# Edge loop of a graph layer: rounds of four groups at fixed buffers, a semaphore per selection buffer

### What is the reference?

```python
def reference(x, src, dst, edge_weight, ...):
    xn = _layernorm(x)                                   # x: 6250 x 256
    # graph layer: 200000 edges, dst sorted and denser at low node numbers
    support = xn @ W_neighbor
    gathered = support[src] * edge_weight[:, None]
    gnn = xn @ W_self + segment_sum(gathered, dst, 6250) + bias
    # linear attention over all nodes: 8 heads of 64
    q, k, v = split(xn @ w_qkv.T); k, v = instance_norm(k), instance_norm(v)
    mix = (q @ (k.T @ v) / 6250) @ w_out.T + b_out      # k.T @ v per head
    x = x + gnn + mix
    # mixture of 8 experts, two per row, hidden width 1024
    return x + ffn(_layernorm(x), Wg, bg, W1, b1, W2, b2)
```

### What was edited?

Groups are taken in rounds of four, one round per turn of all four slots, so that slot, source columns and waits are fixed when the program is built. At the start of a round VectorE copies the round's 32 destination and 32 weight columns to a fixed place. Three stages of blocks differ in groups per turn: four in the first block, four and then two in the second, two in the other three; each block's end has a round of four, and what is left comes in a loop of rounds behind the blocks. Each selection buffer has a semaphore of its own, counted once per turn. TensorE waits for the gathered slot itself; GpSimd no longer passes a message on. The pairs of factors of a window column share one semaphore per buffer. ScalarE waits once for both of its first steps.

```diff
+STAGES = ((0, 1, ((0, 8, (4,)),)), (1, 2, ((0, 4, (4,)), (4, 8, (2, 2)))), (2, HEAVY, ((0, 8, (2, 2)),)))
+ROUNDS_HEAVY = sum((b1 - b0) * (sum((j1 - j0) // len(gs) for j0, j1, gs in parts) + 1) for b0, b1, parts in STAGES)
...
+        def rounds_of(eng, body, end):
+
+            first = 0
+            for b0, b1, parts in STAGES:
+                per_block = sum((j1 - j0) // len(gs) for j0, j1, gs in parts) + 1
+                with eng.Fori(b0, b1) as b:
+                    at = first - b0 * per_block
+                    for j0, j1, gs in parts:
+                        n = len(gs)
+                        with eng.Fori(j0 // n, j1 // n) as k:
+                            turns = [(g, k * n + u) if n > 1 else (g, k) for u, g in enumerate(gs)]
+                            body(b, turns, b * per_block + k + (at - j0 // n))
+                        at += (j1 - j0) // n
+                    end(b, b * per_block + at)
+                first += (b1 - b0) * per_block
...
-                def tell_landed(s, value):
-
-                    pool.wait_ge(gathered[s], value)
-                    pool.sem_inc(landed, 1)
-
                 def gather_round(i, later):
 
                     for s in range(RING):
                         if s == 1:
+                            if later:
+                                wait_apart(pool, (gathered[2], i * (16 * GT)), (gathered[3], i * (16 * GT)))
                             take_sources(within(pool.snap(r0 + i), 0, ROUNDS - 1), 1)
                         if s == 3:
+                            wait_apart(pool, (gathered[0], i * (16 * GT) + 16 * GT), (gathered[1], i * (16 * GT) + 16 * GT))
                             take_sources(within(pool.snap(r0 + i + 1), 0, ROUNDS), 0)
                         wait_apart(pool,
                                    (idx_ready, i * 2 + s // 2 + 1),
@@ -735,17 +756,12 @@
                                 out=G[:, s, t, :], out_offset=None, in_=support_d,
                                 in_offset=bass.IndirectOffsetOnAxis(ap=idxs[:, s * GT + t:s * GT + t + 1], axis=0),
                             ).then_inc(gathered[s], 16)
-                            if t == GT // 2 and s > 0:
-                                tell_landed(s - 1, i * (16 * GT) + 16 * GT)
-                            elif t == GT // 2 and later:
-                                tell_landed(RING - 1, i * (16 * GT))
 
                 take_sources(r0, 0)
                 gather_round(0, False)
                 rounds = within(pool.snap(pool.snap(ROUNDS - r0) & MASK), LIGHT_LEAST, ROUNDS)
                 with pool.Fori(1, rounds) as i:
                     gather_round(i, True)
-                tell_landed(RING - 1, rounds * (16 * GT))
...
-                def groups_from(i, n):
-                    g = within(dve.snap(r0 * RING + i), 0, GROUPS - n)
-                    return [(within(dve.snap(g + j), 0, GROUPS - 1), *rest) for j, rest in enumerate(groups_of(dve, g, n))]
-
-                def select_node(g, first, low0, end):
+                def groups_from(r):
+                    g = within(dve.snap(r0 * RING + r * RING), 0, GROUPS - RING)
+                    groups = groups_of(dve, g, RING)
+                    dve.wait_ge(ps_free, groups[0][0] + 1)
+                    nc.vector.tensor_copy(cols, dst_wts[:, :, bass.ds(g * GT, RING * GT)]).then_inc(cols_ready, 1)
+                    wait_apart(dve, (cols_ready, r + 1))
+                    return [(s, *group) for s, group in enumerate(groups)]
+
+                def select_node(s, first, low0, end):
                     with dve.Fori(first, end) as n:
                         b = within(dve.snap(n - first), 0, TILES - 1)
-                        dve.wait_ge(s_ready, n * GT + 1)
+                        sums = dve.snap(n + 1)
                         for t in range(GT):
-                            c = bass.ds(g * GT + t, 1)
-                            dve.wait_ge(s_used, n * GT + t + 1)
-                            nc.vector.tensor_scalar(S[:, t, :], nodes[:, bass.ds(b * P, P)], dstf[:, c], wts[:, c],
-                                                    ALU.is_equal, ALU.mult).then_inc(s_ready, 1)
+                            dve.wait_ge(s_used[t], sums)
+                            c = s * GT + t
+                            nc.vector.tensor_scalar(S[:, t, :], nodes[:, bass.ds(b * P, P)], cols[:, 0, c:c + 1], cols[:, 1, c:c + 1],
+                                                    ALU.is_equal, ALU.mult).then_inc(s_ready[t], 1)
                         add_sum(n + 1)
                         dve.reg_mov(low_before, within(dve.snap(b * P + low0), 0, NODES - 1))
 
@@ -897,15 +921,16 @@
                     at = within(dve.snap(place * WIDE + j * (TURNS * WIDE)), 0, P - WIDE)
                     places = nodes.rearrange("p (h d) -> p h d", d=P)[:, :, bass.ds(at, WIDE)]
                     with dve.Fori(pb, end) as kk:
+                        turn = dve.snap(kk + 1)
                         for t in range(UNROLL):
                             c = bass.ds(chunk(dve, kk, pb, f, t), 1)
-                            dve.wait_ge(lr_used[s], kk * UNROLL + t + 1)
+                            dve.wait_ge(lr_used[s][t], turn)
                             if t == UNROLL - 1:
                                 nc.vector.tensor_scalar(L[:, s * UNROLL + t, :], iota[:, :], nlo[:, c], 0.0,
-                                                        ALU.add, ALU.is_equal).then_inc(r_ready[s], 1)
+                                                        ALU.add, ALU.is_equal).then_inc(lr_ready[s][t], 1)
...
+                def body(b, turns, r):
+                    groups = iter(groups_from(r))
+                    for g, j in turns:
                         kt = b * KV_BLOCK + j
                         W = b * PER_BLOCK + j * PER_TURN
+                        select_node(*next(groups))
                         four = windows_of(dve, W)
+                        for q in range(PER_TURN):
+                            if q and q % (PER_TURN // g) == 0:
+                                select_node(*next(groups))
+                            select_place(j, *four[q])
+                            if q == 1:
+                                head_sums(kt)
                         normalise(kt)
+
...
-                def groups_from(i, n):
-                    g = within(pe.snap(r0 * RING + i), 0, GROUPS - n)
-                    return [(pe.snap(i + j), *rest) for j, rest in enumerate(ends_of(pe, g, n))]
-
-                def sum_group(i, first, end):
-                    wait_apart(pe, (landed, i + 1))
-                    slot = within(pe.snap(i & (RING - 1)), 0, RING - 1)
+                def groups_from(r):
+                    g = within(pe.snap(r0 * RING + r * RING), 0, GROUPS - RING)
+                    full = pe.snap(r * (16 * GT) + 16 * GT)
+                    return [(s, full, *group) for s, group in enumerate(ends_of(pe, g, RING))]
+
+                def sum_group(s, full, first, end):
                     with pe.Fori(first, end) as n:
-                        pe.wait_ge(ps_free, n + 1)
+                        sums = pe.snap(n + 1)
+                        pe.wait_ge(ps_free, sums)
                         bank = within(pe.snap(n & 1), 0, 1)
+                        pe.wait_ge(gathered[s], full)
                         for t in range(GT):
-                            pe.wait_ge(s_ready, n * GT + t + 2)
-                            nc.tensor.matmul(psBB[:, bank, 0:D], S[:, t, :],
-                                             G[:, bass.ds(slot, 1), t, :].rearrange("p a d -> p (a d)"),
-                                             start=(t == 0), stop=(t == GT - 1)).then_inc(s_used, 1)
+                            pe.wait_ge(s_ready[t], sums)
+                            nc.tensor.matmul(psBB[:, bank, 0:D], S[:, t, :], G[:, s, t, :],
+                                             start=(t == 0), stop=(t == GT - 1)).then_inc(s_used[t], 1)
                     used_mark = psBB[:, within(pe.snap(end & 1), 0, 1), D:D + 1]
                     pe.wait_ge(ps_free, end + 1)
                     nc.tensor.matmul(used_mark[0:1, :], zeros[:, 0:1], zeros[:, 0:1], start=True, stop=True).then_inc(group_used, 1)
@@ -1014,15 +1044,11 @@
                     pe.wait_ge(evicted, W + j + 1)
                     nc.tensor.matmul(mark[s], zeros[:, :], zeros[:, 0:1], start=True, stop=False)
                     with pe.Fori(pb, end) as kk:
+                        both = pe.snap(kk * 2 + 3)
                         for t in range(UNROLL):
-                            if t < UNROLL - 1:
-                                wait_apart(pe,
-                                           (l_ready[s], kk * (UNROLL - 1) + t + UNROLL),
-                                           (r_ready[s], kk * (UNROLL + 1) + t + 1))
-                            else:
-                                wait_apart(pe, (r_ready[s], kk * (UNROLL + 1) + UNROLL + 1))
```

(131 more changed lines are left out.)

33 lines of the change are left out of this document (17 added, 16 removed).

### Where does the old version spend its time?

One profiled execution on the slowest core, in us unless ns is written; L12 is line 12 of the kernel. 1 busy time (PEld: TensorE's weight loads), 2 busy tenths in 40 slices (PEclk: granted clock), 3 DMA queues, 4 the chain that ended last, 5 costly groups with the idle time before them and its releaser, 6 DMA issues. The chain is left out here.

```text
span 3264.5 us, 60169 instructions
## 1 busy us (share of the span) xinstructions
PE 2481.6 (76%) x11706; PEld 1948.4 (60%) x11707; DVE 1382.2 (42%) x3472; ACT 832.1 (25%) x2530; POOL 1487.7 (46%) x1636
## 2 busy tenths in 40 slices
PE   5567666767666877667666777767858999999998
PEld 4345455445444554445444555545657999999997
DVE  7555454434444344434444344443575222222222
ACT  3243232222222122211122122210124333333332
POOL 2433434443454455545555455654012555445554
PEclk8788877887787878888777877889979999999999
DMA  6411212421222422233222422335480222222222
GB/s 236 130 48 48 61 54 64 122 80 55 66 73 72 127 79 78 83 102 110 81 73 81 136 82 83 87 93 149 153 297 18 36 35 37 37 36 35 37 37 31
DMA packets 160166, 272.79 MB, mean 84 GB/s; under 512 B 29900, under 2 KB 115660, under 8 KB 159788
## 3 DMA queue, kind: packets, MB, share of 16 engines
q0 software_dynamic: 78480, 195.05, 22.7%
q1 hardware_dynamic: 81632, 77.16, 7.5%
HBM read 232.65 MB, written 39.45 MB: 83 GB/s over the span
## 5 line engine op out<-in xcount | busy, mean ns | idle before, releaser
L734 POOL DMA_INDIRECT big<-support_d,big x1088 | 1051.2, 966 | 1103.4 <-PE psBB L1010 679.8
L1005 PE MATMUL psBB<-big 128*128 (+1 forms) x2176 | 608.9, 432 | 176.5 <-issue 105.9
L1005 PEld LDWEIGHTS psBB<-big 128*128 128x128 f32 x2176 | 454.8, 218 | 318.4 <-issue 250.7
L906 DVE TENSOR_SCALAR R_<-big 128x196 f32 x768 | 345.6, 473 | 466.3 <-issue 244.1
L890 DVE TENSOR_SCALAR big<-big 128x128 f32 x1088 | 306.6, 356 | 400.4 <-issue 187.7
L1488 POOL DMA_INDIRECT out<-accs,sidx x104 | 234.5, 2255 | 295.4 <-DVE accs L1562 281.2
L1024 PE MATMUL psD<-R_,xn 128*128 128x196 f32 x840 | 243.5, 434 | 162.8 <-issue 78.5
L1024 PE MATMUL psE<-R_,xn 128*128 128x196 f32 x696 | 217.6, 460 | 121.0 <-issue 91.5
L1024 PEld LDWEIGHTS psD<-R_,xn 128*128 128x128 f32 x840 | 177.6, 244 | 200.9 <-issue 196.9
L1034 PE MATMUL psA<-big 128*128 128x512 f32 x392 | 234.2, 753 | 41.9 <-issue 41.9
L1024 PEld LDWEIGHTS psE<-R_,xn 128*128 128x128 f32 x696 | 158.9, 262 | 150.7 <-issue 147.8
(11 more groups left out here) (283 smaller groups left out, 2687.3 us busy)
## 6 DMA issues: line engine op xcount, KB each, us to landing
big<-support_d SPq DMA_DIRECT2D x140, 128.0 KB
big<-support_d,big POOLq DMA_INDIRECT x1088
big<-w POOLq DMA_DIRECT2D x16, 1024.0 KB, 13.2
sup_s_<-support_d SPq DMA_DIRECT2D x105, 128.0 KB
big<-xnT_d SPq DMA_DIRECT2D x98, 128.0 KB, 4.7
out<-accs SPq DMA_DIRECT2D x7, 896.0 KB, 10.9
accs<-x POOLq DMA_DIRECT2D x5, 896.0 KB, 9.5
xnT_d<-xT SPq DMA_DIRECT2D x25, 128.0 KB, 1.8
```

Source lines behind the costliest of these rows:

```text
L734: nc.gpsimd.indirect_dma_start(out=G[:, s, t, :], out_offset=None, in_=support_d, in_offset=bass.IndirectOffsetOnAxis(ap=idxs[:, s * GT + ...
L906: nc.vector.tensor_scalar(R[:, s * UNROLL + t, :].rearrange("p (h d) -> p h d", d=WIDE), places, key[:, c], wts[:, c], ALU.is_equal, ALU.m ...
L1005: nc.tensor.matmul(psBB[:, bank, 0:D], S[:, t, :], G[:, bass.ds(slot, 1), t, :].rearrange("p a d -> p (a d)"), start=(t == 0), stop=(t == ...
```

### What were the times without the change?

| | |
|---|---|
| median of 3 runs | 3258.37 us (3255.93 to 3269.03) |
| the profiled execution's own time | 3266.42 us |
| its span | 3264.5 us |
| TensorE matmul busy | 2481.6 us (76%) |
| VectorE busy | 1382.2 us (42%) |
| GpSimd busy | 1487.7 us (46%) |
| ScalarE busy | 832.1 us (25%) |
| light gathers (L734) | 1088, 1051.2 us, mean 966 ns |
| light selections (L890) | 1088, 306.6 us |

### What was predicted before the run?

The prediction took TensorE and the chain around it, not the gathers, to bound the edge loop. About 180 us of idle time (147 + 71, less 30 and 10) plus 30 us of clock gave 3258 - 210 = 3048 us, range 2890 to 3200.

### What happened to the run time?

Run time went down by 7.2%.

The changed kernel took 3026.77 us (3014.36 to 3034.98, 8 runs), the kernel before 3258.71 us in 8 runs. The ratio is 0.9277 with a 95% interval of 0.9257 to 0.9296: 0.0723 of 3258.71 us, 236 us, were saved; the two medians are 232 us apart. The profiled execution took 3011.48 us; its span is 3009.6 us.

A forecast was written before the change was run, and what follows sets the result against it.

The forecast's parts named there:

- TensorE and the chain around it: Edge loop: these set the span, not the gathers; PE busy 279.14 us of 400, GpSimd 208.07 us.
- TensorE's issue time: PE idle ending in issue before group sums, window sums and closing matmul, 327.7 us; 45% (147 us) counted as saved.
- waits on VectorE: PE idle in the edge loop ending on a VectorE selection, 158.2 us; 45% (71 us) counted as saved.
- The clock: Edge loop: fewer holes in PE should lift the granted clock from 0.82, shortening busy work by some 30 us.
- The idle term: Edge loop: 147 us of issue and 71 us of VectorE waits saved, less 30 and 10: about 180 us.
- The moved groups and the copies: About six more groups left behind the blocks cost 30 us; some 34 VectorE copies, one per round, cost 10 us.
- The way to a slower end: Issue time is instruction delivery during gathers; longer bodies and first-block groups outweigh savings: about 3300 us; slower 0.09.

### Why was the prediction right, and where it was wrong?

The main cause of the 236 us is the register work that left the engines' instruction queues: the values that each wait was compared with and the addresses that were worked out for each operand, with the waits that they carried. With all of it put back, and the rounds and the placing of the groups kept, the kernel took 1.0058 of the time before, where the changed kernel takes 0.9277. VectorE, TensorE and ScalarE then had 7780, 7890 and 4025 sequencer instructions in the loop (register work, waits and branches, which a queue executes by itself); the kernel before has 7870, 7990 and 4074, the changed one 5108, 3747 and 3260.

**The time.** 3048 us were forecast, 3026.77 measured. That the two are so close is in part luck: one term of the sum did not come at all, and two others came out larger.

**What bounds the loop.** The prediction held that TensorE and the chain around it set the span, not the gathers. That fits: GpSimd's idle time ahead of the gathers still ends mostly on TensorE's closing matmul, for 388.8 us (679.8 before). It priced the saving mainly by TensorE's issue time, idle time in which nothing that the profile shows is waited for, 147 us, and took 71 us for waits on VectorE. That weighting missed: VectorE's register work was worth more than TensorE's. The group part's register work put back on VectorE's queue alone cost 0.0383, 125 us; on TensorE's alone 0.0167, 54 us; the windows' semaphores, on three queues, 0.0128, 42 us. 2022 more sequencer instructions on VectorE made 125 us, 62 ns each, and 2348 more on TensorE 54 us, 23 ns each. With the waits' values alone put back on TensorE, 958 more, the time did not move (0.9268, interval 0.9231 to 0.9305).

TensorE's idle time ahead of the group sums, the window sums and the closing matmuls shows how. With VectorE's work put back, what ended on VectorE rose from 176 to 273 us, 112 of them ahead of the closing matmuls, and issue time only from 155 to 167 us. With TensorE's own put back, issue time rose from 155 to 311 us, but what ended on VectorE fell from 176 to 91 us: about half of the added issue time stands where TensorE had waited for VectorE.

On VectorE's queue, in the loop before, 441 of the 963 us of sequencer instructions passed beside work of the engine (963 and 950 us of the two, 1472 us in their union); in the other 522 us the engine stood still. The Trainium skill, in "Perfetto Trace Analysis", section "DVE / Act Engine Instruction (TENSOR_ADD, Activation, etc)", has it that the sequencer pushes an instruction into a queue and can then fetch the next while the first waits or executes. The trace agrees, with those 441 us.

One thing was not separated. In the kernel before, and wherever addresses were put back, nearly all the waits of that queue's group part (1088) stand on the register instruction that works out the address. In the changed kernel 952 of the 1088 stand on the engine's own instruction, and so they do where the waits' values alone came back on TensorE and cost nothing. No run has the addresses without such waits, so how much of the price is the time of the register instruction and how much the queue's being held at the wait stays open. Values beside such waits do cost: on VectorE the addresses alone cost 58 us, and 951 more instructions for the waits' values another 67 us.

**The idle time.** 45% of 328 us of issue and of 158 us of waits on VectorE, less 40 us, made 178 us. TensorE's idle time in the loop fell by 150 us. The issue time gave more than its 147 us: it fell from 328 to 155 us, by 172, in front of the window sums and the closing matmuls, though hardly in front of the group sums (100.6 to 89.1 us). The 71 us of the waits on VectorE did not come: 158 us became 170. The prediction counted all 158 as waits for selections, but 69.5 + 23.5 us of them are for the factors of the windows, and these became 69.7 + 62.7. TensorE is ready for them sooner: with its own register work put back they were 25.0 + 35.1 us.

**The clock.** This term was mis-sized: 30 us were counted, and about the same matmuls took 100 us less (1476.43 to 1376.42 us of busy time), at a mean granted clock of 0.85 in place of 0.81. At the lower of its two levels, 1.2 GHz, TensorE spent 591 us of the loop in place of 840. The idle term was 28 us too large and this one 70 us too small, so the loop of the profiled execution came out some 40 us shorter than summed; the profiled executions are 255 us apart, the medians 232. The clock followed the idle time: with all register work back TensorE's share of busy time is 70% again and its clock 0.81, where the changed kernel has 74% and 0.85. The Trainium skill, in "TensorE: Matmul & The Clock Gate", Part 1, names 1.2 and 2.4 GHz as the two states and activity as what releases the higher one. The trace agrees as far as it goes, with 0.81 in the loop and 0.99 in the expert layer, where TensorE is busy 631 of 644 us.

**The moved groups and the copies.** 30 us for the longer rest behind the blocks and 10 us for the copies were counted as loss. The rest did grow, from 104 to 183 us, but the blocks gave about as much back: rounds and placing without the saved register work made the kernel 0.6%, 19 us, slower. Given the savings, the placing does matter: with 28, 28, 24, 24, 20 groups a block in place of 36, 28, 20, 20, 20 the kernel took 40 us more. That the last three blocks, with fewer groups, shrank by 290 us is for the larger part the placing: with the register work back they are still 177 us shorter than before. But the placing only moves this time: the first two blocks are then 98 us longer and the rest behind the blocks 82, so the loop takes 2175 us where the kernel before has 2172.

**The way to a slower end.** Issue time that is the delivery of instructions while gathers load the DMA engines, made worse by longer bodies, was named. The kernel did not get slower: the loop is 250 us shorter, and the instruction queues moved 66 packets in place of 54, some 0.1% of the DMA engines' time. A slow kind of register instruction, more frequent while gathered rows move, does show (below), and whether it is such a delivery was not tried. It does not carry the price on VectorE: of those that wait for nothing and took over 500 ns there are 368 in the changed kernel and 368 with VectorE's work put back, 125 us slower.

### What carries over to other kernels?

Count the register instructions per unit of work on each queue, not only the busy time: over 1088 selections of 345 ns, one address less for each was worth 58 us on VectorE and one wait value less another 67 us, though its busy share in this loop was only 44%. Give each buffer of a ring its own semaphore, so that one value serves a whole turn, and lay rounds so that slots and scalar columns are fixed when the program is built; a copy of 0.20 us per round can pay for 32 addresses. Put such work back one queue at a time, and all of it at once, before a shorter stretch is put down to a new schedule.

### What did the runs show that was not expected?

Register instructions have two speeds. Most take 30 to 110 ns, as the medians above show, but on three queues a few hundred take about 700 ns: in the loop before 400 of VectorE's, 284 us in all, 326 of TensorE's, 233 us, and 195 of ScalarE's, 140 us (those over 500 ns that wait for nothing, without the loads of table values, from the trace); of GpSimd's 468 register instructions none does. After, VectorE still has 368, TensorE 33; with the register work back on TensorE's waits alone TensorE had 222, without any loss of time. In the kernel before they cover 24% of the loop's time on one queue or another, 37% of the time in which gathered rows were moving and 16% of the rest. What makes them slow was not tried and stays open.

A register in the source is not always register work in the queue: a slot taken from the masked group number, which gives the same slot at the same place of every round, left 136 register instructions of each kind on the line of the group sums, where a slot counted in a register made 1224.
